# Where the softmax denominators' transposes, the mask weights and the mask transfers stand in a layer's iteration

## The chip, the cores and the metric

The kernel runs on one core of a Trainium2 chip. The metric is the device time of one execution in microseconds (us). The core has five engines with a queue of instructions each: TensorE (PE, matrix products; its weight loads are listed as PEld), VectorE (DVE), ScalarE (ACT), GpSimd (POOL) and SyncE (SP, here only the issuer of DMA transfers). Each works through its queue in order; semaphores tie the queues together.

## The reference

Eight sequences of 256 positions with 128 channels go through three residual layers: a layer of attention with gated experts (the "FFN"), a delta-rule layer, and the first layer once more with the same weights. The change touches the first and third:

```
q, k   = x Wq, x Wk                        16 heads of 64
v      = per head, the two best of 8 experts' x Wv, weighted by sigmoid(gate)
attn   = softmax(q k / 8) v                # softmax = exp / denominator
mask_o = one-hot of the two best of 8 output experts, per position and head
res    = sum over heads h and experts e of mask_o[t,h,e] * (attn[t,h] Wo[e])
x      = x + 0.5 * res
```

## The kernel before

One sequence is one item. An item passes three stages, and one turn of the loop (an iteration) works on the `front` stage of item i+2, the `attend` stage of item i+1 and the `output` stage of item i side by side. The table FFN_ORDER, built from BETWEEN and AFTER, sets the order of the steps; every engine walks the same table and issues its own part of each step. `scores k` (k = 0 to 7) and `values g` (g = 0 to 3) are the attention; BETWEEN[k] stands behind `scores k`, AFTER[k] behind the `values` that may follow.

The steps that matter here, for one item:

- `values 3` (PE L1220, L1225) ends the sums of exponentials; ACT copies them to `den` (L1011).
- `denT`: PE turns `den` (two 128x128 transposes, L1273) into a bank of PSUM.
- `weights`: DVE takes the reciprocal (L911), multiplies it with the item's output mask `masko` (L914), and transposes the product into `maskT` (L917). SP then issues four DMAs that spread `maskT` to `maskP` (L526). POOL makes the block products `bdo` from `maskP` in four instructions of 8 blocks each (L659).
- `keep`: DVE copies the next item's mask to `masko` (L937). `v`: DVE transposes the mixed values (L943), without which `values 0` can't start. `aT`: DVE transposes the attention's output (L920).
- `omix0`, `omix1`: PE multiplies `aT` with `bdo` (L1284, 32 small products in each). `omix0` needs two of POOL's four instructions and `aT`, `omix1` all four. ACT copies the result to `yT` (L1065).

In the kernel before, `denT`, `weights` and their transfers belong to the `output` stage and stand behind `scores 0` of the iteration after the one whose `values 3` made `den`. The order around the boundary is: ... `values 3`, `vmix2`, `mT`, `vmix3`, `normalize`, next iteration: `scores 0`, `v`, `denT`, `weights`, `keep`, `scores 1`, `xT`, `aT`, `scores 2`, `low`, `gate`, `pv0`, `values 0`, `top 0`, `omix0`, `pv1`, `top 1`, `scores 3`, `qk 0`, `omix1`, ... (An engine skips the steps in which it has no part. `scores` 0, 1 and 2 lie ahead of `values 0`, `scores 3` between `pv1` and `qk 0`.) `top 0` and `top 1` are DVE work on the gates (L847 to L853); `qk 0` is a projection on PE whose low part DVE takes (L880) behind `top 1`.

In each of the two phases (first and third layer) six iterations have all three stages. The seventh output comes in a turn without `front` work ("drain"), the eighth in a turn that has `output` alone ("tail").

Of the kernel before, what the change touches and what calls it, by code (L numbers as in the profile page):

```python
# [19 lines left out]
ALU = mybir.AluOpType  # L20
# [3 lines left out]
B, L, C = 8, 256, 128  # L24
P = 128
# [26 lines left out]


NG, GH = 4, 4
BETWEEN = {0: ["v", "denT", "weights", "keep"], 1: ["xT", "aT"], 2: ["low", "gate", "pv0"], 3: [("qk", 0), "omix1"],
           4: [("qk", 2)], 5: [("shift", 1), ("qk", 4)], 6: [("shift", 3), ("qk", 6)], 7: [("shift", 5), ("qk", 7), "vmix0"], 8: [("shift", 7)]}
AFTER = {2: [("top", 0), "omix0", "pv1", ("top", 1)], 3: [("top", 2), ("qk", 1)],
         4: [("shift", 0), ("top", 3), "mix", "res", ("qk", 3)],
         5: [("shift", 2), "pvT", ("qk", 5)], 6: [("shift", 4)],
         7: [("shift", 6), "vmix1", "stats"], 8: ["vmix2", "mT", "vmix3", "normalize"]}  # L60
STAGE_OF = {"denT": "output", "weights": "output", "aT": "output", "res": "output", "keep": "attend", "hold": "attend", "v": "attend", "stats": "norm", "normalize": "norm"}
STAGE_OF.update({f"omix{j}": "output" for j in range(2)})
FFN_ORDER = [("attend", "hold")]
for k in range(9):
# [134 lines left out]
def build(nc, hid, conv_w, dWq, dWk, dWv, dWb, dWg, norm_w, dWo, fWq, fWk, fWv, fWs, fWd, fWo, out):  # L199
    with ExitStack() as ctx:  # L200
# [302 lines left out]
        @block.sync  # L503
        def _(sp):
            sp.dma_start(x[:, 0:NT, :], hid[0:1].rearrange("b (n p) c -> p (b n) c", p=P)).then_inc(first_in, 16)
            sp.dma_start(wst[:, 0:8, :], fWq.rearrange("h d c -> (h d) c").rearrange("(n p) c -> p n c", p=P)).then_inc(Wqk_in, 16)
            sp.dma_start(wst[:, 8:16, :], fWk.rearrange("h d c -> (h d) c").rearrange("(n p) c -> p n c", p=P)).then_inc(Wqk_in, 16)
            sp.dma_start(wost[:, :, :], fWo.rearrange("e f d -> f e d")).then_inc(Wo_in, 16)
            sp.dma_start(x[:, NT:B * NT, :], hid[1:B].rearrange("b (n p) c -> p (b n) c", p=P)).then_inc(hid_in, 16)
            sp.dma_start(convw[:, :], conv_w).then_inc(dw_in, 16)  # L510
            sp.dma_start(normw[:, :], norm_w.unsqueeze(0).to_broadcast([P, DV])).then_inc(dw_in, 16)
            at = 0
            for w in (dWq, dWk, dWv, dWg, dWb):
                sp.dma_start(dW[:, at:at + w.shape[1]], w).then_inc(dw_in, 16)
                at += w.shape[1]
            sp.dma_start(dWo_sb[:, :], dWo).then_inc(dw_in, 16)

            def ffn_turn(phase):
                def turn_of(jobs, i, norm, front, attend, output, part=None):
                    if output is not None and (part is None or "weights" in part):  # L520
                        n = output + phase * B
                        sp.wait_ge(maskT_ready, n + 1)
                        if n:
                            sp.wait_ge(bdo_ready, 4 * n)
                        for j in range(GH):
                            sp.dma_start(maskP[32 * j:32 * j + 32, :, :], maskT[j::GH, :, :]).then_inc(maskP_in, 16)  # L526
# [13 lines left out]
        def _(pool):  # L540
# [93 lines left out]
            def ffn_turn(phase):  # L634
                def turn_of(jobs, i, norm, front, attend, output, part=None):
                    for stage, what in FFN_ORDER:
                        if part is not None and what not in part:
                            continue
                        if attend is not None and what == "hold":
                            pool.wait_ge(xlo_ready, attend + (phase * B + 1))  # L640
                            turn(pool, jobs, "ST01", i)
                            pool.sem_inc(keys_free, 1)
                            pool.tensor_copy(keyh[:, :], xTh[:, :])
                            pool.tensor_copy(keyl[:, :], xTl[:, :]).then_inc(keys_held, 1)
                        elif norm is not None and what == "stats":
                            pool.wait_ge(var_ready, norm + (2 * phase * B + 1))
                            pool.tensor_tensor(rstd[:, :], vare[:, :], neg_half16[:, 0:NT], ALU.pow).then_inc(rstd_ready, 1)
                        elif stage == "front" and front is not None:
                            if what == "mix":
                                pool.wait_ge(mixT_ready, front + (phase * B + 1))  # L650
                                for j in range(0, NL, 8):
                                    pool.tensor_tensor(mix_rows[:, j:j + 8, :, :],  # L652
                                                       mixT[:, :, j:j + 8].rearrange("p h l -> p l h").unsqueeze(2).to_broadcast([P, 8, 4, H]),
                                                       own_half[:, :].unsqueeze(1).unsqueeze(3).to_broadcast([P, 8, 4, H]),
                                                       ALU.mult).then_inc(bdv_ready, 1)
                        elif output is not None and what == "weights":
                            pool.wait_ge(maskP_in, 16 * GH * (output + (phase * B + 1)))
# [11 lines left out]
        def _(dve):  # L669
# [164 lines left out]
            def ffn_turn(phase):  # L834
                def turn_of(jobs, i, norm, front, attend, output, part=None):
# [53 lines left out]
                    def front_step(what):  # L889
# [12 lines left out]
                        elif name == "shift":  # L902
                            head_max(2 * c)
                            head_max(2 * c + 1)

                    def output_step(what):
                        if what == "weights":

                            b = jobs.bank("denT")
                            filled(dve, jobs, "denT", i)  # L910
                            step.link(dve.reciprocal(rden[:, :].rearrange("p (n g j) -> p n g j", n=NT, g=NG),  # L911
                                                     bank[b][:, 0:L].rearrange("p (n j c) -> p n c j", n=NT, j=GH)[:, :, 0:NG, :]))
                            dve.sem_inc(free[b], 1)
                            step.link(dve.tensor_tensor(maskw[:, :, :].rearrange("p e (n h) -> p n h e", n=NT), masko[:, :, :, :],  # L914
                                                        rden[:, :].rearrange("p (n h) -> p n h", n=NT).unsqueeze(3).to_broadcast([P, NT, H, E]),
                                                        ALU.mult))
                            dve.transpose(maskT[:, :, :], maskw[:, :, :]).then_inc(maskT_ready, 1)  # L917
                        elif what == "aT":
                            for half in range(2):
                                last = dve.transpose(aT[:, :, 32 * half:32 * half + 32], attnT[:, half, :, :])  # L920
                            last.then_inc(aT_ready, 1)
# [6 lines left out]
                    for stage, what in FFN_ORDER:  # L928
# [3 lines left out]
                            front_step(what)  # L932
                        elif stage == "output" and output is not None:
                            output_step(what)
                        elif attend is not None and what == "keep":

                            step.link(dve.tensor_copy(masko[:, :, :, :], mask[:, :, 1, :, :]))  # L937
# [184 lines left out]
        def _(pe):  # L1122
# [32 lines left out]
            def ffn_turn(phase):  # L1155
                def turn_of(jobs, i, norm, front, attend, output, part=None):
# [108 lines left out]
                            done(last, "mT")  # L1265

                    def output_step(what):
                        if what == "denT":
                            pe.wait_ge(den_ready, output + (phase * B + 1))
                            pe.sem_inc(free[7], 1)  # L1270
                            o = out_of("denT")
                            for t in range(NT):
                                last = pe.transpose(o[:, P * t:P * t + P], den[:, P * t:P * t + P], ident[:, :])  # L1273
                            done(last, "denT")
                        elif what[0:4] == "omix":
                            j = int(what[4])
                            if j == 0:
                                pe.wait_ge(aT_ready, output + (phase * B + 1))
# [17 lines left out]
                    for stage, what in FFN_ORDER:  # L1296
# [7 lines left out]
                        elif stage == "attend" and attend is not None:  # L1304
# [4 lines left out]
                            elif name == "values":  # L1309
                                if c == 0:  # L1310
                                    pe.wait_ge(v_ready, attend + (phase * B + 1))
                                attended(c)
                    if front is not None and (part is None or "mT" in part):

                        all_moved(pe, jobs, [f"qk{c}" for c in range(NPAIR)] + ["mT"], i)
# [161 lines left out]
```

## Time and profile before

| | |
|---|---|
| median of 3 runs | 1258.22 us (1256.47 to 1261.33) |
| the profiled execution | 1251.16 us, of it 1249.4 us span between the first and the last instruction |
| PE busy | 1085.1 us, 87% of the span |
| DVE, ACT, POOL busy | 815.5, 537.8, 270.9 us |
| mean granted TensorE clock | 0.929 |

Busy time counts instructions that run, not those that wait. The granted clock is 1.00 at 2.4 GHz; a mean between 0.5 and 1.00 says that a part of the stretch ran at 1.2 GHz. In a timeline row, the bracket at the end is the idle time of that engine just before the row, and what ended it; "issue" there means that the profile shows nothing the engine waited for.

### The profile page before, as it was taken

How to read it: one execution, taken by the hardware profiler on the slowest of the kernel's cores; microseconds unless marked ns; L12 is line 12 of the kernel's file. 1: busy time of each engine (PE TensorE's matmuls, PEld its weight loads, DVE VectorE, ACT ScalarE, POOL GpSimd, SP SyncE). 2: the span in 40 equal slices, each digit the busy share in tenths (PEclk: the TensorE clock that was granted, in tenths of full speed). 3: DMA queues.
4: the chain of work that ended last, by engine and by line, in shares of the span. 5: the costliest groups of instructions: out<-in, count | busy, mean ns of one | idle time of the engine just before them, and what ended most of it. 6: DMA issues, size and time to landing. Idle time of an engine off the chain costs nothing.

```text
span 1249.4 us, 32014 instructions
## 1 busy us (share of the span) xinstructions
PE 1085.1 (87%) x13914; PEld 832.7 (67%) x13914; DVE 815.5 (65%) x1474; ACT 537.8 (43%) x1088; POOL 270.9 (22%) x273
## 2 busy tenths in 40 slices
PE   5788989898998985788898987888989898898985
PEld 4666767676676764677777766666767676676763
DVE  5877767786877732566666664676857786876721
ACT  3344454554544443233333331345454554454442
POOL 6212122223132112111111101112222213122111
PEclk8799989998998998899999996898989998998988
DMA  3000000000000000000000000000000000000001
GB/s 97 1 1 6 1 6 2 5 2 5 6 1 6 2 6 6 1 3 3 3 3 3 3 3 1 2 1 6 2 5 2 6 4 3 6 2 6 2 5 39
DMA packets 12457, 8.23 MB, mean 7 GB/s; under 512 B 2976, under 2 KB 12320, under 8 KB 12320
## 3 DMA queue, kind: packets, MB, share of 16 engines
q1 hardware_dynamic: 11504, 5.79, 1.7%
q8 instruction: 112, 1.84, 0.6%
q10 hardware_dynamic: 816, 0.39, 0.1%
q14 instruction: 25, 0.20, 0.1%
HBM read 3.04 MB, written 1.05 MB: 3 GB/s over the span
## 4 chain that ended last, share of the span: by engine, by line
PE 60%; DVE 24%; issue 9%; POOL 3%; ACT 2%; DMA 1%; SPq 0%; DVEq 0%; POOLq 0%; ACTq 0%
PE bank L1220 7%; PE bank L1367 6%; DVE negm L886 6%; PE bank L1255 5%; DVE pvT L874 5%; PE bank L1196 4%; PE bank L1204 4%; PE bank L1205 3%; PE bank L1207 3%; PE bank L1206 3%; PE bank L1225 3%; DVE qkl L880 3%; PE bank L1180 3%; PE bank L1284 2%; PE bank L1187 2%
## 5 line engine op out<-in xcount | busy, mean ns | idle before, releaser
L1001 ACT ACTIVATE PT<-bank 128x512 f32<-128x512 f32 x256 | 153.1, 599 | 118.2 <-PE bank L1207 116.6
L886 DVE TENSOR_REDUCE negm<-bank 128x2 f32<-128x512 f32 x256 | 165.4, 692 | 47.4 <-PE bank L1196 47.3
L880 DVE TENSOR_TENSOR qkl<-bank,qkh 128x512 fp32r<-128x512 f32 x128 | 88.3, 689 | 116.8 <-ACT qkh L1014 116.3
L659 POOL TENSOR_TENSOR bdo<-maskP,own 128x512 f32<-128x512 f32 x64 | 102.2, 1625 | 264.5 <-DMA maskP<-maskT 264.5
L652 POOL TENSOR_TENSOR bdv<-mixT,own_half 128x512 f32<-128x512 f32 x64 | 84.4, 1349 | 266.0 <-DVE mixT L870 266.0
L1014 ACT ACTIVATE qkh<-bank 128x512 fp32r<-128x512 f32 x128 | 76.5, 598 | 140.0 <-PE bank L1189 136.5
L1220 PE MATMUL bank<-PT,v 128*32 128x256 f32 x2048 | 123.8, 382 | 1.6 <-ACT PT L1001 1.6
L1196 PE MATMUL bank<-xTh,qkh 128*128 128x256 f32 x512 | 101.8, 313 | 22.3 <-DVE negm L886 21.2
L1204 PE MATMUL bank<-qkh,keyh 128*128 128x512 f32 x256 | 118.7, 464 | 0.0
L1196 PEld LDWEIGHTS bank<-xTh,qkh 128*128 128x128 f32 x512 | 78.1, 199 | 50.3 <-issue 37.3
L1284 PE MATMUL bank<-bdo,aT 128*64 128x64 f32 x1024 | 49.9, 270 | 69.2 <-issue 52.2
L1007 ACT ACTIVATE attn<-bank 128x256 f32<-128x256 f32 x128 | 68.6, 641 | 96.0 <-PE bank L1220 90.4
L943 DVE STREAM_TRANSPOSE v<-vm 128x2048 f32<-128x2048 f32 x16 | 72.2, 4515 | 53.7 <-ACT vm L1040 53.7
L1205 PE MATMUL bank<-qkl,keyh 128*128 128x512 f32 x256 | 103.3, 404 | 0.0
L1207 PE MATMUL bank<-nmT,sel 128*128 128x512 f32 x256 | 103.1, 403 | 0.0
L1206 PE MATMUL bank<-qkh,keyl 128*128 128x512 f32 x256 | 102.8, 401 | 0.0
L1284 PEld LDWEIGHTS bank<-bdo,aT 128*64 128x64 f32 x1024 | 45.2, 180 | 79.3 <-issue 76.8
L1220 PEld LDWEIGHTS bank<-PT,v 128*32 128x32 f32 x2048 | 60.4, 109 | 53.5 <-issue 15.2
L1065 ACT ACTIVATE yT<-bank 64x256 f32<-64x256 f32 x128 | 50.1, 391 | 102.6 <-PE bank L1284 101.4
L1187 PE MATMUL bank<-xTh,Gh 128*128 128x256 f32 x256 | 80.9, 316 | 9.8 <-DVE qkl L880 9.8
L1189 PE MATMUL bank<-xTh,Gl 128*128 128x256 f32 x256 | 75.8, 296 | 0.0
L1188 PE MATMUL bank<-xTl,Gh 128*128 128x256 f32 x256 | 75.7, 296 | 0.0
(218 smaller groups left out, 2070.0 us busy)
## 6 DMA issues: line engine op xcount, KB each, us to landing
maskP<-maskT SPq DMA_DIRECT2D x64, 32.0 KB, 1.9
x<-L_attn_hidden_states SPq DMA_DIRECT2D x1, 896.0 KB, 8.8
out<-x SPq DMA_DIRECT2D x1, 896.0 KB, 4.8
bdv<-L_ffn_Wq SPq DMA_DIRECT2D x1, 512.0 KB, 5.0
bdv<-L_ffn_Wk SPq DMA_DIRECT2D x1, 512.0 KB, 7.2
bdv<-L_ffn_Wv ACTq DMA_DIRECT2D x1, 256.0 KB, 5.8
bdv<-L_ffn_Wo SPq DMA_DIRECT2D x1, 256.0 KB, 7.7
x<-L_attn_hidden_states SPq DMA_DIRECT2D x1, 128.0 KB, 2.7
```

The source lines that it names most:

```text
L659: pool.tensor_tensor(bdo[:, j:j + 8, :, :], maskP[:, :, j:j + 8].rearrange("p e l -> p l e").unsqueeze(2).to_broadcast([P, 8, 8, E]), own4 ...
L880: dve.tensor_tensor(qkl[:, c, :, :], bank[b][:, :].rearrange("p (a t) -> p a t", a=2), qkh[:, c, :, :].bitcast(F32), ALU.subtract).then_in ...
L886: dve.tensor_reduce(negm[:, :, h], bank[b][:, :].rearrange("p (n j) -> p n j", n=NT), X, ALU.max, negate=True).then_inc(free[b], 1)
L1001: act.activation(PT[:, slot:slot + 2, t, :], read(f"ST{c}{t}")[:, :].rearrange("p (a i) -> p a i", a=2), ACT.Exp, scale=DH ** -0.5).then_i ...
L1187: pe.matmul(oa, Gh[:, h, :], xTh[:, :], start=True, stop=False)
L1196: last = pe.matmul(o[:, L * t:L * t + L], qkh[:, c, a, P * t:P * t + P], xTh[:, :], start=True, stop=True)
L1204: pe.matmul(o[:, :], keyh[:, tj], qh, start=True, stop=False)
L1205: pe.matmul(o[:, :], keyh[:, tj], ql, start=False, stop=False)
L1206: pe.matmul(o[:, :], keyl[:, tj], qh, start=False, stop=False)
L1207: done(pe.matmul(o[:, :], sel[:, c, :], nmT[:, :, :].rearrange("p a i -> p (a i)"), start=False, stop=True), f"ST{c}{t}")
L1220: last = pe.matmul(o[32 * j:32 * j + 32, L * half:L * half + L], v[:, H * tj + h, 32 * half:32 * half + 32], PT[:, h % 8, tj, :], start=(t ...
L1284: last = pe.matmul(o[heads(s), DH * k:DH * k + DH], aT[:, l, :], bdo[:, l, :, :].rearrange("p m e -> p (m e)"), start=True, stop=True)
```

## The change

`denT` and `weights` become steps of the `attend` stage and stand at the end of the item's own iteration, `denT` behind `vmix3` and `weights` behind `normalize`. POOL's part of `weights`, the block products, becomes a step of its own, `blocks`, at the place where `weights` was. The four DMAs go with `weights`; the instructions are the same ones, in number and shape.

```
-BETWEEN = {0: ["v", "denT", "weights", "keep"], ...
+BETWEEN = {0: ["v", "blocks", "keep"], ...
...
-         7: [("shift", 6), "vmix1", "stats"], 8: ["vmix2", "mT", "vmix3", "normalize"]}
-STAGE_OF = {"denT": "output", "weights": "output", "aT": "output", ...
+         7: [("shift", 6), "vmix1", "stats"], 8: ["vmix2", "mT", "vmix3", "denT", "normalize", "weights"]}
+STAGE_OF = {"denT": "attend", "weights": "attend", "blocks": "output", "aT": "output", ...
...
(SP)
-                    if output is not None and (part is None or "weights" in part):
-                        n = output + phase * B
+                    if attend is not None and (part is None or "weights" in part):
+                        n = attend + phase * B
                         sp.wait_ge(maskT_ready, n + 1)
...
(POOL)
-                        elif output is not None and what == "weights":
+                        elif output is not None and what == "blocks":
                             pool.wait_ge(maskP_in, 16 * GH * (output + (phase * B + 1)))
...
(DVE: the body of "weights" unchanged, now called output_weights)
+                        elif attend is not None and what == "weights":
+                            output_weights()
...
(PE: the body of "denT" unchanged, its count now that of attend)
+                            elif what == "denT":
+                                pe.wait_ge(den_ready, attend + (phase * B + 1))
```

PE's queue at the boundary of two iterations, before: the last step of one (`vmix3`, from pvT and bdv), `scores 0` of the next in banks 4 and 5, then `denT`, and the first product of `scores 1`.

```order
L1255 MATMUL bank1<-pvT,bdv 64x64 x15
L1204 MATMUL bank4<-qkh,keyh 128x512 [waits keys_held,free2,free4,free1,free0]
L1205 MATMUL bank4<-qkl,keyh 128x512
L1206 MATMUL bank4<-qkh,keyl 128x512
L1207 MATMUL bank4<-nmT,sel 128x512
L1204 MATMUL bank5<-qkh,keyh 128x512 [waits free5]
L1205 MATMUL bank5<-qkl,keyh 128x512
L1206 MATMUL bank5<-qkh,keyl 128x512
L1207 MATMUL bank5<-nmT,sel 128x512
L1273 MATMUL bank0<-ident,den 128x128 [waits den_ready,free0]
L1273 MATMUL bank0<-ident,den 128x128
L1204 MATMUL bank4<-qkh,keyh 128x512 [waits free4]
```

The same place in the changed kernel (its lines are three higher here, `denT` is L1314):

```order
L1258 MATMUL bank0<-pvT,bdv 64x64 [waits bdv_ready,free0]
L1258 MATMUL bank0<-pvT,bdv 64x64 x15
L1314 MATMUL bank1<-ident,den 128x128 [waits den_ready,free1]
L1314 MATMUL bank1<-ident,den 128x128
L1207 MATMUL bank4<-qkh,keyh 128x512 [waits keys_held,free2,free4,free0,free1]
L1208 MATMUL bank4<-qkl,keyh 128x512
```

`denT` has moved ahead of `scores 0`, eight products earlier. Banks 0 and 1 have changed sides throughout; `denT` still takes the bank that `vmix2` had, one step before `vmix3`.

DVE's queue at the same boundary, before: `normalize` (xn), `v`, the three instructions of `weights`, `keep`, `aT`.

```order
L704 TENSOR_SCALAR xn<-x,mean,rstd 128x128 [waits rstd_ready]
L704 TENSOR_SCALAR xn<-x,mean,rstd 128x128
L943 STREAM_TRANSPOSE v<-vm 128x64x32 [waits free6,free1,free0]
L911 RECIPROCAL rden<-bank0 128x32 [waits full0]
L914 TENSOR_TENSOR maskw<-masko,rden 128x32x8 [waits dve_step]
L917 STREAM_TRANSPOSE maskT<-maskw 128x256 [waits dve_step]
L937 COPY masko<-mask 128x256
L920 STREAM_TRANSPOSE aT<-attn 128x32x32 [waits dve_step]
```

The same place in the changed kernel:

```order
L704 TENSOR_SCALAR xn<-x,mean,rstd 128x128 [waits rstd_ready]
L704 TENSOR_SCALAR xn<-x,mean,rstd 128x128
L910 RECIPROCAL rden<-bank1 128x32 [waits full1]
L913 TENSOR_TENSOR maskw<-masko,rden 128x32x8 [waits dve_step]
L916 STREAM_TRANSPOSE maskT<-maskw 128x256 [waits dve_step]
L946 STREAM_TRANSPOSE v<-vm 128x64x32 [waits free6,free0,free1]
L940 COPY masko<-mask 128x256
L921 STREAM_TRANSPOSE aT<-attn 128x32x32 [waits dve_step]
```

The three instructions of `weights` have moved ahead of `v`, which now stands behind the wait for `denT` (full1). The queues of SP, POOL and ACT hold the same instructions in the same order as before.

## Rows read from the trace of the kernel before

**Rows 1.** Waits: engine, line, who ended them; us in total, times, longest us.

```profile
POOL bdo L659 <- DMA maskP<-maskT: 264.5, 16, 29.1
...
PE bank L1284 <- issue: 52.2, 14, 4.7
...
PE bank L1284 <- POOL bdo L659: 17.0, 3, 8.2
```

**Rows 2.** Windows of two iterations: length; PE, PEld, DVE, ACT, POOL busy; PEclk; DMA.

```profile
116.72:120.06 3.34, 0.00 (x0) 0.03 (x1) 3.24 (x4) 0.34 (x1) 3.34 (x3) 0.94 0.00 0
120.06:126.12 6.06, 6.06 (x48) 4.70 (x48) 2.18 (x2) 3.35 (x7) 3.43 (x2) 0.75 0.01 3
...
163.43:172.19 8.76, 8.76 (x75) 5.80 (x73) 8.51 (x10) 5.78 (x12) 0.00 (x0) 1.00 0.05 16
172.19:176.26 4.07, 0.00 (x1) 0.03 (x1) 3.93 (x5) 0.34 (x1) 3.53 (x3) 0.76 0.00 1
176.26:183.20 6.94, 6.94 (x49) 5.20 (x49) 0.45 (x1) 3.34 (x7) 2.97 (x2) 0.65 0.00 0
183.20:220.50 37.30, 36.10 (x440) 28.34 (x440) 27.73 (x47) 18.08 (x33) 6.69 (x7) 1.00 0.01 2
```

**Rows 3.** Timeline of POOL: bdv and bdo products, three stretches.

```profile
139.11 5.30 POOL L652 TENSOR_TENSOR bdv<-mixT,own_half 128x512 f32<-128x512 f32 x4 [15.62 <-DVE mixT L870]
...
172.73 6.50 POOL L659 TENSOR_TENSOR bdo<-maskP,own 128x512 f32<-128x512 f32 x4 [14.52 <-DMA maskP<-maskT]
...
397.52 3.15 POOL L659 TENSOR_TENSOR bdo<-maskP,own 128x512 f32<-128x512 f32 x2 [14.06 <-DMA maskP<-maskT]
```

**Rows 4.** Timeline of DVE around the boundary and behind it.

```profile
126.93 0.69 DVE L880 TENSOR_TENSOR qkl<-bank,qkh 128x512 fp32r<-128x512 f32 x1 [4.65 <-ACT qkh L1014]
...
142.85 4.46 DVE L874 STREAM_TRANSPOSE pvT<-pv 128x2048 f32<-128x2048 f32 x1
...
162.27 4.52 DVE L943 STREAM_TRANSPOSE v<-vm 128x2048 f32<-128x2048 f32 x1 [3.73 <-ACT vm L1040]
166.68 0.32 DVE L911 RECIPROCAL rden<-bank 128x32 f32<-128x32 f32 x1
...
167.81 0.45 DVE L917 STREAM_TRANSPOSE maskT<-maskw 128x256 f32<-128x256 f32 x1
...
168.46 2.37 DVE L920 STREAM_TRANSPOSE aT<-attn 128x1024 f32<-128x1024 f32 x2
...
174.98 1.73 DVE L853 SCALAR_TENSOR_TENSOR gdif<-gsel,gdif 128x512 f32<-128x512 f32 x1
184.00 0.69 DVE L880 TENSOR_TENSOR qkl<-bank,qkh 128x512 fp32r<-128x512 f32 x1 [7.29 <-ACT qkh L1014]
...
482.99 0.36 DVE L911 RECIPROCAL rden<-bank 128x32 f32<-128x32 f32 x1 [8.09 <-PE bank L1273]
```

**Rows 5.** Timeline of PE: scores 0, values 0, and denT in the tail.

```profile
161.47 0.50 PE L1204 MATMUL bank<-qkh,keyh 128*128 128x512 f32 x1
...
169.39 1.93 PE L1220 MATMUL bank<-PT,v 128*32 128x256 f32 x32
...
482.47 0.41 PE L1273 MATMUL bank<-ident,den 128*128 128x128 f32 x2 [0.61 <-ACT den L1011]
```

**Rows 6.** Timeline of ACT: the copy of the denominators.

```profile
158.92 0.42 ACT L1011 ACTIVATE den<-bank 128x256 f32<-128x256 f32 x1
```

**Rows 7.** Windows of omix1, pv0, scores, qk 0 at full clock: two, and all four's sum.

```profile
112.97:113.92 0.95, 0.95 (x4) 0.19 (x2) 0.93 (x1) 0.72 (x2) 0.00 (x0) 1.00 0.00 0
...
125.32:126.12 0.80, 0.80 (x7) 0.66 (x5) 0.00 (x0) 0.60 (x1) 0.00 (x0) 1.00 0.00 0
sum 4.77, PE 4.77 PEld 3.46 DVE 2.72 ACT 3.66 POOL 0.00; mean PE 1.19 PEld 0.86 DVE 0.68 ACT 0.92 POOL 0.00
```

**Rows 8.** Windows of the twelve full iterations from denT to denT: their sum.

```profile
sum 677.28, PE 619.57 PEld 471.51 DVE 492.45 ACT 330.66 POOL 159.79; mean PE 51.63 PEld 39.29 DVE 41.04 ACT 27.55 POOL 13.32
```

**Rows 9.** Windows of the two drains from values 0 to omix1: their sum.

```profile
sum 24.53, PE 15.35 PEld 10.68 DVE 8.50 ACT 7.60 POOL 11.24; mean PE 7.67 PEld 5.34 DVE 4.25 ACT 3.80 POOL 5.62
```

More of the change, by code:

```diff
@@ L54 @@
 NG, GH = 4, 4
-BETWEEN = {0: ["v", "denT", "weights", "keep"], 1: ["xT", "aT"], 2: ["low", "gate", "pv0"], 3: [("qk", 0), "omix1"],
+BETWEEN = {0: ["v", "blocks", "keep"], 1: ["xT", "aT"], 2: ["low", "gate", "pv0"], 3: [("qk", 0), "omix1"],
            4: [("qk", 2)], 5: [("shift", 1), ("qk", 4)], 6: [("shift", 3), ("qk", 6)], 7: [("shift", 5), ("qk", 7), "vmix0"], 8: [("shift", 7)]}
@@ L59 @@
          5: [("shift", 2), "pvT", ("qk", 5)], 6: [("shift", 4)],
-         7: [("shift", 6), "vmix1", "stats"], 8: ["vmix2", "mT", "vmix3", "normalize"]}
-STAGE_OF = {"denT": "output", "weights": "output", "aT": "output", "res": "output", "keep": "attend", "hold": "attend", "v": "attend", "stats": "norm", "normalize": "norm"}
+         7: [("shift", 6), "vmix1", "stats"], 8: ["vmix2", "mT", "vmix3", "denT", "normalize", "weights"]}
+STAGE_OF = {"denT": "attend", "weights": "attend", "blocks": "output", "aT": "output", "res": "output", "keep": "attend", "hold": "attend", "v": "attend", "stats": "norm", "normalize": "norm"}
 STAGE_OF.update({f"omix{j}": "output" for j in range(2)})
@@ L904, in front_step, with output_weights @@
                             head_max(2 * c + 1)
-                    def output_step(what):
[L907 to L918, printed above, removed]
+                    def output_weights():
+                        b = jobs.bank("denT")
+                        filled(dve, jobs, "denT", i)
+                        step.link(dve.reciprocal(rden[:, :].rearrange("p (n g j) -> p n g j", n=NT, g=NG),
+                                                 bank[b][:, 0:L].rearrange("p (n j c) -> p n c j", n=NT, j=GH)[:, :, 0:NG, :]))
+                        dve.sem_inc(free[b], 1)
+                        step.link(dve.tensor_tensor(maskw[:, :, :].rearrange("p e (n h) -> p n h e", n=NT), masko[:, :, :, :],
+                                                    rden[:, :].rearrange("p (n h) -> p n h", n=NT).unsqueeze(3).to_broadcast([P, NT, H, E]),
+                                                    ALU.mult))
+                        dve.transpose(maskT[:, :, :], maskw[:, :, :]).then_inc(maskT_ready, 1)
+                    def output_step(what):
+                        if what == "aT":
                             for half in range(2):
@@ L1267, in output_step @@
                     def output_step(what):
[L1268 to L1275, printed above, removed]
+                        if what[0:4] == "omix":
                             j = int(what[4])
@@ L1312, in turn_of @@
                                 attended(c)
+                            elif what == "denT":
+                                pe.wait_ge(den_ready, attend + (phase * B + 1))
+                                pe.sem_inc(free[7], 1)
+                                o = out_of("denT")
+                                for t in range(NT):
+                                    last = pe.transpose(o[:, P * t:P * t + P], den[:, P * t:P * t + P], ident[:, :])
+                                done(last, "denT")
                     if front is not None and (part is None or "mT" in part):
```

## The prediction, made before the change was run

> **What bounds the kernel now.** I read the waits first, since PE is busy 87% of the span and the question is what fills its gaps. The reader should look there for PE's line L1284, the products with `bdo`: PE idles 52.2 us ahead of it in 14 places, and 17.0 us more in three, mostly in the two tails [rows 1]. POOL itself stands 264.5 us waiting for the transfers that feed these products [rows 1]. Then I cut two iterations into windows at `denT`, at the end of `values 0`, at `omix0` and at `omix1` [rows 2]. From `denT` to the end of `values 0` (8.76 us) PE is busy throughout at clock 1.00; then it stands still for 3.34 us in the one iteration and 4.07 us in the other; and the stretch from `omix0` to `omix1`, where PE is busy without a break, takes 6.06 and 6.94 us at a mean clock of 0.75 and 0.65. From `omix1` on the clock is back at 1.00 for 37.30 us. So the stop costs twice, once as idle time and once as slow products behind it.
>
> What ends the stop is labelled "issue", so it has to be found. In the second iteration POOL starts its four products at 172.73 and needs 6.50 us [rows 3]; two of them, all that `omix0` asks for, are done at about 172.73 + 3.25 = 175.98, and `omix0` starts at 176.26 [rows 2]. `aT`, the other input, is ready at 168.46 + 2.37 = 170.83 [rows 4], before PE arrives at 172.19. So the block products end the wait, and before them comes the chain `v`, `weights`, transfers, POOL, one behind the other: `v` holds DVE from 162.27 to 166.68, `maskT` ends at 168.26, and 4.47 us later POOL begins [rows 3, 4].
>
> **The change, part by part.** Nothing is added or removed: two transposes, three DVE instructions and four transfers per item stand elsewhere. Following the second iteration:
>
> `denT` now starts where `scores 0` did, at 161.47 [rows 5]. `den` is ready at 158.92 + 0.42 = 159.34 [rows 6], so PE doesn't wait for it, and the two transposes cost PE what they cost before. In the tail the reciprocal begins 0.52 us after `denT` (482.47 to 482.99) [rows 4, 5]; so here at 161.99. From reciprocal to the end of `maskT` it takes 168.26 - 166.68 = 1.58 us [rows 4]: `maskT` is done at 163.57, 4.69 us earlier than before. The four transfers go with it; SP has nothing else to issue meanwhile, and the way from `maskT` to POOL's start stays at 4.47 us: 168.04. Nothing is queued ahead of the block products on POOL, which stood idle 14.52 us before them [rows 3].
>
> POOL's first two products now run beside DVE's transposes. The price of a pair lies between 2 x 1.33 = 2.65 us (as the four `bdv` products of 5.30 us, the last of which runs beside the transpose `pvT`, 4.46 us long and no slower than `v` with 4.52) and 3.25 us (as now) [rows 3, 4]. They are done at 170.7 to 171.3. PE arrives at 172.19, so 0.9 to 1.5 us are to spare, and the stop is gone.
>
> What is queued behind the moved wait: DVE now waits for `denT` ahead of `v`. `v` starts when `weights` ends, about 163.5 instead of 162.27, 1.2 us later; it ends at 168.0, and PE asks for it at 169.39 [rows 4, 5]. The margin of 1.4 us hides it; without that cover each us would be one of PE's. `aT` loses the 1.2 us but no longer has the 1.58 us of `weights` ahead of it: it ends at about 170.5 instead of 170.83.
>
> Then the gates' chain on DVE, `top 0` and `top 1`. It doesn't move with PE. It ended 4.65 us before DVE's next work became possible in the first iteration and 7.29 us before it in the second [rows 4]. With the gains that follow from the next paragraph (3.34 + 6.06 - 4.77 = 4.63 and 4.07 + 6.94 - 4.77 = 6.24 us) that leaves 0.02 and 1.05 us, plus the 0.3 us by which `aT` is earlier. It just fits, and POOL's products end earlier beside this chain than before. I cost it at nothing, with a bound of 1 us an iteration above.
>
> The stretch from `omix0` to `omix1` at full clock is the sum of its four parts elsewhere at clock 1.00: 4.77 us [rows 7]. An iteration is then 8.76 + 4.77 + 37.30 = 50.83 us, and the twelve of them 610.0 us instead of 677.28 [rows 8]: 67.3 us less.
>
> The Trainium skill, "TensorE: Matmul & The Clock Gate", section "HAM oscillation — how this bites in real kernels", says that a stop which recurs in a loop drops the array's clock anew each time, and that work after it pays. The trace agrees with its 0.65 and 0.75 behind each stop [rows 2].
>
> The two drains take 24.53 us together from `values 0` to `omix1` [rows 9]. Without `gate` and `pv0` (some 2 x 0.95 us [rows 7]) PE comes to `values 0` about 1.9 us sooner, so there the late `v` shows: 1.9 - 1.4 = 0.5 us of wait. With `values 0` at 172.19 - 169.39 = 2.80 us, and `omix0` and a pair of `scores` at 4.77 - 0.95 - 0.80 = 3.02 us (`pv1` and `qk 0` are missing [rows 7]), a drain takes 6.3 us: 24.53 - 12.6 = 11.9 us less for both.
>
> The tails keep their wait: there `denT`, `weights`, transfers and products follow `values 3` with nothing between, in either order. Nothing gained, nothing lost.
>
> **The sum.** 67.3 + 11.9 = 79.2 us. The profiled execution's 1251.16 us become 1172.0 us. The median of the runs shown is 7.06 us above the profiled execution. An iteration of the second kind costs (4.07 + 6.94) - (3.34 + 6.06) = 1.6 us more than one of the first [rows 2], all of it in and behind the stop, so a part of these 7 us may be stops of the longer kind, and go with them; the rest would stay. I put the forecast between 1172.0 and 1258.22 - 79.2 = 1179.0, at 1176 us.
>
> **The rivals.**
>
> *The clock stays low.* If something other than the stop lowers the clock there, only the idle time goes: 52.2 us less the 1.0 us of `v` in the drains, so 1200 us. For it: the stretch lies behind `omix0`'s many small products. Against it: `omix1` with the same products, ahead of the 37.30 us, runs at 1.00 [rows 2, 7]. 7 in 100.
>
> *DVE becomes the bound.* If the gates' chain comes 1 to 2 us late each iteration, because POOL's products slow its two-input instructions as L853 shows (1.73 us for 512 elements, where L880 with as many takes 0.69 [rows 4]), PE waits at `qk 0`'s low part and 12 to 24 us of the gain are lost: 1184 to 1200 us. For it: a remainder of 0.02 us in the first iteration. Against it: the products start 4.7 us earlier and are out of the way for the end of the chain. 8 in 100.
>
> *POOL's products hold up DVE's transposes*, which ends on the other side. Now `aT` stands beside POOL's work, before it did not. If a product and a transpose exclude each other, `aT` waits for up to four products, 6.5 us, and ends at 177.0; `omix0` starts there, after 176.26 as now, and the clock falls as now. From a delay of 5.7 us on (176.26 - 170.5) the change costs time; at 6.5 us it is 0.8 us in the iterations of the second kind and, reckoned from 120.06 in the first kind, 1.5 us: 14 us in twelve, 1265 us. Against it: `pvT` beside a `bdv` product [rows 3, 4]. 4 in 100.
>
> The Trainium skill, "SBUF — State Buffer", section "Who interferes with whom", has the rule for this: a VectorE instruction with two inputs in SBUF contends with a GpSimd one that reads SBUF, and one with at most one input outside the two-port modes doesn't. By it the transposes go free, and 1172.0 us stands, while the gates' two-input instructions are the ones at risk. The trace agrees as far as L853 with 1.73 us and `pvT` with 4.46 us go [rows 4].
>
> *The transfers don't move.* If SP or POOL held the earlier `maskT` back behind other work, the stop would stay and the time be that of now, about 1251 to 1258 us. Against it: POOL's 14.52 us idle [rows 3] and SP's empty queue. 2 in 100.
>
> **How the numbers follow.** The forecast as worked out has 79 in 100; its own range is 1164 to 1188: from 8 us below the sum, a choice, about as far as one execution stands from the median here, to 9 us above 1179.0, which is a DVE chain that comes 0.75 us late twelve times. With the clock and DVE cases up to 1204 the range is 1162 to 1204. A difference of under 0.5% (6 us) can't be told from none in this kernel. Faster: 79 + 7 + 8 = 94 in 100; the same: 2 of the unmoved transfers, and 1 of a milder lock; slower: 3.
>
> **What would show it.** In the changed profile: PE's wait at L1287 (`omix0`, now three lines lower) gone but for the three of the tails; granted clock 1.00 from `omix0` to `omix1`, and that stretch at 4.8 us; `denT` to `denT` at 50.8 us; `v` beginning some 1.2 us later behind `scores 0`; POOL's start some 4.5 us behind `maskT`, unchanged; DVE's idle time ahead of the first `qkl` near 0 to 1 us. A PE wait at `values 0` would show `v` late; one at `qk 1` the gates' chain; a clock under 1.00 behind a short stop the first rival. The prediction is wrong if transposes beside POOL's products take longer than 4.5 and 1.2 us, or if the way from `maskT` to POOL grows by more than 1.5 us.

## The result, and the profile after

The changed kernel takes 1184.45 us (median of 4 runs, 1178.2 to 1193.32) where the kernel before, run beside it, takes 1257.35 (4 runs): a ratio of 0.944, interval 0.940 to 0.948. That is 5.6% faster (72.9 us between the medians), and inside the range. Its profiled execution took 1178.2 us, with a span of 1176.5 us and a mean granted clock of 0.956 instead of 0.929.

First the waits of the changed kernel, columns as in [rows 1]:

```profile
POOL bdo L659 <- DMA maskP<-maskT: 192.8, 16, 28.1
...
PE bank L1199 <- DVE negm L886: 20.9, 32, 3.3
PE bank L1280 <- POOL bdo L659: 16.8, 3, 8.1
PE bank L1190 <- DVE qkl L880: 9.8, 16, 1.5
```

L1280 holds the products with `bdo` now. (The prediction's last paragraph called the line L1287, which is wrong: they moved up by four lines, not down by three.) The 52.2 us that PE stood ahead of them in 14 places have no row any more; the three places of 16.8 us are left as they were.

Then windows of the second iteration: `denT` to `omix0`, `omix0` to `omix1`, `omix1` to the next `denT`; columns as in [rows 2].

```profile
159.07:169.73 10.66, 10.66 (x87) 7.22 (x83) 9.97 (x9) 6.92 (x14) 4.82 (x4) 1.00 0.04 14
169.73:174.43 4.70, 4.70 (x52) 3.67 (x48) 4.05 (x6) 3.71 (x8) 0.78 (x1) 1.00 0.00 0
174.43:209.78 35.35, 34.13 (x431) 26.79 (x430) 26.59 (x46) 16.90 (x31) 6.68 (x7) 1.00 0.01 2
```

PE is busy throughout from `denT` to `omix1`, and the stretch behind `omix0` takes 4.70 us at clock 1.00 where it took 6.06 and 6.94. (`scores 0` stands behind `denT` now, so the first window holds it and the third doesn't: the one is 2 us longer for that, the other shorter.) All twelve full iterations, `denT` to `denT`, the first, the last and the sum:

```profile
108.37:159.07 50.70, 49.51 (x564) 37.68 (x560) 40.66 (x60) 27.54 (x52) 12.31 (x11) 1.00 0.01 4
...
1072.52:1123.26 50.74, 49.49 (x564) 37.67 (x560) 38.95 (x49) 27.53 (x52) 11.65 (x10) 1.00 0.01 4
sum 608.25, PE 593.82 PEld 452.02 DVE 483.80 ACT 330.41 POOL 146.24; mean PE 49.49 PEld 37.67 DVE 40.32 ACT 27.53 POOL 12.19
```

They take 69.0 us less than the 677.28 of [rows 8]. What happens inside the second one shows in the timelines. DVE, at the boundary and up to the first `qkl`:

```profile
159.55 0.36 DVE L910 RECIPROCAL rden<-bank 128x32 f32<-128x32 f32 x1 [3.40 <-PE bank L1314]
...
160.72 0.45 DVE L916 STREAM_TRANSPOSE maskT<-maskw 128x256 f32<-128x256 f32 x1
161.09 4.44 DVE L946 STREAM_TRANSPOSE v<-vm 128x2048 f32<-128x2048 f32 x1
165.43 1.00 DVE L940 COPY masko<-mask 128x256 f32<-128x256 f32 x1
166.46 2.37 DVE L921 STREAM_TRANSPOSE aT<-attn 128x1024 f32<-128x1024 f32 x2
...
169.89 1.17 DVE L848 TENSOR_TENSOR gdif<-gate,gmax 128x512 f32<-128x512 f32 x1
...
173.26 0.69 DVE L853 SCALAR_TENSOR_TENSOR gdif<-gsel,gdif 128x512 f32<-128x512 f32 x1
175.24 0.69 DVE L880 TENSOR_TENSOR qkl<-bank,qkh 128x512 fp32r<-128x512 f32 x1 [1.28 <-ACT qkh L1017]
```

POOL's block products, and PE's `values 0` and `omix0` in the same iteration, then in the first drain:

```profile
164.91 5.60 POOL L659 TENSOR_TENSOR bdo<-maskP,own 128x512 f32<-128x512 f32 x4 [9.10 <-DMA maskP<-maskT]
```

```profile
167.00 1.93 PE L1223 MATMUL bank<-PT,v 128*32 128x256 f32 x32
...
169.73 1.15 PE L1280 MATMUL bank<-bdo,aT 128*64 128x64 f32 x32
...
419.25 1.93 PE L1223 MATMUL bank<-PT,v 128*32 128x256 f32 x32 [0.58 <-DVE v L946]
...
422.37 1.15 PE L1280 MATMUL bank<-bdo,aT 128*64 128x64 f32 x32 [0.33 <-DVE aT L921]
...
425.50 1.15 PE L1280 MATMUL bank<-bdo,aT 128*64 128x64 f32 x32
```

`maskT` ends at 160.72 + 0.45 = 161.17, POOL starts 3.74 us later, and half of its 5.60 us is over at about 167.7. `aT` ends at 168.83. PE arrives at 169.73 and finds both: no bracket. In the drain, which is two steps shorter for PE, it waits 0.58 us for `v` and 0.33 us for `aT`.

Iterations (69.0 us) and drains (10.9 us, below) make 79.9 us, but the profiled execution is only 73.0 us shorter. The rest is given back elsewhere: the start, up to the first `scores 0`, took 108.56 us instead of 106.00, and the middle of the delta layer, which the change doesn't touch, 5.5 us more; what lies around that middle took 1.1 us less. The middle is taken up behind the experiments.

### The profile page after: what moved, and what is told of

The parts are those of the page before. It is cut to its first block, busy times and chain, and to the rows that moved or that the text cites. A ratio compares the mean times of both kernels' runs of the same rounds, so it can differ in the third digit from the quotient of the medians.

```text
span 1176.5 us, 32012 instructions
## 1 busy us (share of the span) xinstructions
PE 1067.3 (91%) x13914; PEld 818.3 (70%) x13914; DVE 809.2 (69%) x1474; ACT 538.0 (46%) x1088; POOL 257.9 (22%) x273
## 3 DMA queue, kind: packets, MB, share of 16 engines
HBM read 3.04 MB, written 1.05 MB: 3 GB/s over the span
## 4 chain that ended last, share of the span: by engine, by line
PE 63%; DVE 25%; issue 5%; POOL 3%; ACT 2%; DMA 1%; SPq 0%; DVEq 0%; POOLq 0%; ACTq 0%
PE bank L1223 7%; PE bank L1370 7%; DVE negm L886 6%; PE bank L1258 6%; DVE pvT L874 6%; PE bank L1199 4%; PE bank L1207 4%; PE bank L1210 4%; PE bank L1209 4%; PE bank L1208 4%; DVE qkl L880 3%; PE bank L1228 3%; PE bank L1183 3%; PE bank L1190 2%; POOL vm L627 2%
## 5 line engine op out<-in xcount | busy, mean ns | idle before, releaser
L659 POOL TENSOR_TENSOR bdo<-maskP,own 128x512 f32<-128x512 f32 x64 | 88.7, 1418 | 192.8 <-DMA maskP<-maskT 192.8
L1207 PE MATMUL bank<-qkh,keyh 128*128 128x512 f32 x256 | 111.1, 434 | 0.0
L1208 PE MATMUL bank<-qkl,keyh 128*128 128x512 f32 x256 | 100.7, 394 | 0.0
L1258 PEld LDWEIGHTS bank<-pvT,bdv 64*64 64x64 f32 x2048 | 65.6, 136 | 14.1 <-issue 9.7
L1258 PE MATMUL bank<-pvT,bdv 64*64 64x64 f32 x2048 | 74.5, 223 | 0.0
L874 DVE STREAM_TRANSPOSE pvT<-pv 128x2048 f32<-128x2048 f32 x16 | 70.6, 4413 | 0.0
```

What stands on the lines that cost most here:

```text
L874: dve.transpose(pvT[:, :, :].rearrange("p l d -> p d l"), pv[:, :, :, :, :].rearrange("p n e x d -> p d (n e x)")).then_inc(pvT_ready, 1)
L1207: pe.matmul(o[:, :], keyh[:, tj], qh, start=True, stop=False)
L1208: pe.matmul(o[:, :], keyh[:, tj], ql, start=False, stop=False)
L1258: last = pe.matmul(o[r, DH * k:DH * k + DH], mix_rows[r, 8 * j + k, :, :].rearrange("p m h -> p (m h)"), pvT[r, 8 * j + k, :], start=True, ...
```

## The experiments

The ratios stand against runs of the kernel before on the same chip. The theory: `omix0` waits for POOL's products, which are late because `weights` stands behind `v` on DVE, and the stop alone lowers the clock of the products behind it. Rivals: the clock falls there anyway; `denT` on PE is what counts; other sides of the banks help; the margin is smaller than it looks, because DVE becomes the bound.

**The changed kernel again**, unaltered.

> The changed kernel once more, beside the next three. Theory (the stop ahead of omix0 and the slow clock behind it are what went away): iterations of 50.7 us from denT to denT as before, time 1178 to 1190 us. What the profile of the change left open is that the start and the delta layer took some 7 us longer than in the kernel before, in stretches with a lower granted clock. If that belongs to the execution and not to the change, those stretches are elsewhere or missing in this profile; if it belongs to the change (bank sides), they stand at the same places.

1179.95 us (6 runs), ratio 0.9405 (0.936 to 0.945). The twelve iterations take 50.68 to 50.73 us each, and the first `denT` comes at 104.56 instead of 108.37 us: the longer start belonged to the first execution, not to the kernel.

**POOL late by one, two and four products.** The first products are made twice, with the same values, ahead of the step `blocks` in every turn that has an `attend` stage (n = 1, 2, 4):

```
                         elif output is not None and what == "blocks":
                             pool.wait_ge(maskP_in, 16 * GH * (output + (phase * B + 1)))
+                            if attend is not None:
+                                for j in range(0, 8 * n, 8):
+                                    step.link(pool.tensor_tensor(bdo[:, j:j + 8, :, :], ...
```

> The changed kernel with one more block product on POOL ahead of the four (the first one made twice), in every turn that has attention: about 1.4 us of delay. Theory: two products were ready 2.1 us before PE came to omix0, so the delay fits into the margin, iterations stay at 50.7 us and the time at that of the changed kernel. Rival (DVE's share of the contention bounds the iteration: the gates' chain had only 1.3 us to spare): the chain is slowed and iterations get 0.5 to 1 us longer, 6 to 12 us in all.

One: 1177.13 us, 0.9385 (0.933 to 0.944), iterations of 50.68 to 50.73 us, no stop. The delay of 1.4 us lies in the margin.

> The same with two more products, about 2.8 us of delay: 0.7 to 1.5 us beyond the margin. Theory: PE stops 0.7 to 1.5 us ahead of omix0 in the twelve full iterations. If the clock falls with any stop, each costs 1.3 us or more on top (16 to 25 us and more in all beyond the idle time); if a short stop leaves the clock at 1.00, the iterations are longer by the stop alone, 51.4 to 52.2 us, 8 to 18 us in all. Rival (something else than the wait for the block products made the iteration long): nothing changes.

Two: 1193.51 us, 0.952 (0.946 to 0.957). PE now stops 0.97 to 1.07 us ahead of each `omix0`, and the iterations take 51.74 to 51.82 us. Windows of the stop and of the stretch behind it, and the stretch behind a drain's stop of 2.05 us:

```profile
169.98:170.98 1.00, 0.00 (x1) 0.03 (x1) 0.97 (x2) 0.35 (x1) 1.00 (x2) 1.00 0.00 0
170.98:175.68 4.70, 4.70 (x48) 3.67 (x48) 4.56 (x5) 3.27 (x7) 3.46 (x2) 1.00 0.00 0
...
429.61:432.74 3.13, 3.13 (x40) 2.44 (x40) 2.84 (x5) 1.88 (x5) 2.69 (x3) 1.00 0.02 5
```

In the iterations the products behind run at clock 1.00, so these stops cost what they last and nothing more. That isn't so for every short stop: in the second drain of this run 2.19 us were followed by 4.53 us at a mean clock of 0.66, for the work that took 3.13 us in the first. DVE is nearly always busy in both stretches of the iteration, beside POOL, without being late for PE.

> The same with four more products, about 5.6 us of delay, which undoes what the moved transfers gave. Theory: PE stops 3.5 to 5 us ahead of omix0, the clock falls behind it, iterations are back at 55 to 58 us and the time at 1245 to 1270 us. Rival (the gain came from the order on DVE, the bank sides or the denominators' place, not from when the block products are ready): most of the gain stays, time under 1210 us.

Four: 1271.97 us, 1.016 (1.009 to 1.022). The same two windows:

```profile
178.52:183.03 4.51, 0.00 (x1) 0.03 (x1) 4.37 (x5) 0.38 (x1) 4.43 (x4) 0.88 0.00 0
183.03:190.36 7.33, 7.33 (x49) 5.49 (x49) 2.17 (x2) 3.34 (x7) 3.42 (x2) 0.61 0.00 0
```

A stop of 4.51 us, and behind it 7.33 us at a mean clock of 0.61 for what takes 4.70 at 1.00. With `denT`, weights, transfers and queue as in the changed kernel, late block products alone bring back the time before, and some more, since this stop is longer than the 3.34 and 4.07 us of [rows 2]. (`aT`, the other input, is ready at 177.56 us there, 5.5 us before `omix0` starts.)

**The kernel before, with its stop filled.** 28 products whose result is not used stand ahead of `omix0` on PE; the block products come as late as before.

```
                             j = int(what[4])
+                            o = out_of(what)
+                            if j == 0 and attend is not None:
+                                for _ in range(28):
+                                    pe.matmul(o[:, 0:L], Gh[:, 0, :], xTh[:, :], start=True, stop=True)
```

> The kernel before, with 28 products on PE that nobody uses (256 columns each, 0.12 us each at full clock, 3.4 us) written into omix0's bank ahead of its waits, in all turns with attention. PE then works through what was the stop; the block products come no sooner. Theory (the stop itself lowers the clock): stretches from omix0 to omix1 at clock 1.00 and 4.8 us, iterations of 54 to 55 us, 24 us less in twelve and about 3 us in the drains: near 1230 us, ratio 0.98. Rival (the clock falls because of omix0's many small products, whatever stands before them): the clock stays at 0.65 to 0.75 behind the filler, time as before.

The timeline of PE in the first iteration, and a window of the stretch behind `omix0` (L1287 here) in the second:

```profile
115.97 3.58 PE L1280 MATMUL bank<-xTh,Gh 128*128 128x256 f32 x28
...
119.49 1.15 PE L1287 MATMUL bank<-bdo,aT 128*64 128x64 f32 x32
```

```profile
173.79:178.50 4.71, 4.71 (x49) 3.68 (x49) 2.14 (x2) 3.27 (x7) 3.41 (x2) 1.00 0.01 3
```

`omix0` starts about as late as it did (12.21 and 12.28 us behind `denT` in the first two iterations, 12.10 and 12.83 before), but the stretch behind it has the clock 1.00 and takes 4.71 us. The iterations' sum falls by 21.9 us, to 655.4 (24 expected): this is the price of the low clock, less what PE still waits for the products behind the filler (0.66 to 1.49 us in five of the twelve). The rival that the many small products lower it falls. The kernel's time falls by less: 1248.2 us, 0.994 (0.991 to 0.998), where 1230 was expected, because the delta layer's middle became 19.4 us longer (and what lies around it 4.6 us shorter). A second execution of this kernel, and one more of the kernel before, were profiled to see whether that repeats.

> The kernel before once more, for its profile alone. Open is why the time fell by 5 us less than the iterations did. Theory (the delta layer, whose instructions are the same in all these kernels, takes 367 to 385 us as its clock falls in one execution or another): in this profile too it is as likely to be over as under 374 us. Rival (the delta layer is longer whenever the attention before it ran without stops): it is at 367 to 371 us again, as in the one profile of this kernel.

> The kernel before with the filler products ahead of omix0 once more, for its profile alone. Its first profile had iterations shorter by 21.9 us in all but a delta layer of 385 us, so that little of it showed in the time. Theory (chance of the execution): the delta layer is nearer 375 us here. Rival (it follows from an attention without stops, or from the filler): 380 us and more again.

Before: 1246.88 us, delta middle 219.13 (219.94 in the first). Filled: 1244.74 us, delta middle 240.94 (239.33 in the first). The filler's difference repeats, so it seems to follow from the program and not from the execution.

**The kernel before, with DVE's order alone changed**: `denT` and `weights` ahead of `v`, in the same iteration as before.

```
-BETWEEN = {0: ["v", "denT", "weights", "keep"], ...
+BETWEEN = {0: ["denT", "weights", "v", "keep"], ...
```

> The kernel before with a change of order alone: denT and weights stay in the next iteration, but stand ahead of v instead of behind it. maskT is then ready 2.7 us sooner and v 3.1 us later. Theory (all that counts is when the block products are ready against PE, with v as the price): values 0 waits about 0.5 us for v, omix0 0 to 0.5 us for the products, the clock stays up; iterations of 51.2 to 51.8 us, 62 to 70 us less, 1188 to 1196 us. Rival (the place of denT on PE, ahead of scores 0, is what makes the change work): v is so late that PE stops 2 us and more, and less than half of the gain is there, over 1220 us.

1198.71 us (6 runs), 0.956 (0.951 to 0.961), and iterations of 51.75 to 52.71 us, both a little above the ranges expected. PE in the second iteration:

```profile
169.12 1.93 PE L1220 MATMUL bank<-PT,v 128*32 128x256 f32 x32 [0.45 <-DVE v L943]
...
172.49 1.15 PE L1284 MATMUL bank<-bdo,aT 128*64 128x64 f32 x32 [0.57 <-issue]
```

Three quarters of the gain (4.4 of 5.6 to 6%) come from the order of four DVE instructions. What is left to the move across the iteration's boundary is 1.6 us in this iteration (52.28 us against 50.69). Of that 1.0 us are the two short stops of 0.45 and 0.57 us, since `denT` comes one `scores` pair later than in the changed kernel. Another 0.4 us are at `qk 1`: PE waits 0.83 us for DVE's `qkl` there instead of 0.40, because the gates' chain, with 1.75 us for L849 beside POOL's products, leaves DVE no pause ahead of it. In eight of the twelve iterations the wait ahead of `omix0` (0.54 to 0.63 us) is not for the products but for `aT`, behind the late `v`.

**`denT` alone moved**, to where the changed kernel has it; `weights` stays behind `v`.

```
-BETWEEN = {0: ["v", "denT", "weights", "keep"], ...
+BETWEEN = {0: ["v", "weights", "keep"], ...
...
+         7: [("shift", 6), "vmix1", "stats"], 8: ["vmix2", "mT", "vmix3", "denT", "normalize"]}
```

> Half of the change: the denominators' transposes on PE move to the end of their own iteration, while DVE's weights, the transfers and the block products stay where they were, behind v. Theory: DVE comes to weights only when v is done, 3 us after the old denT already, so nothing is gained or lost: iterations of 55.5 to 57.7 us, time within 0.5% of the kernel before. Rival (PE's denT between scores 0 and scores 1 held something up): some of the gain, 10 us or more.

1256.58 us (10 runs), 0.9999 (0.996 to 1.004): nothing. An input that comes early is worth nothing while the instruction that takes it stands behind another.

**The changed kernel with its banks on the sides of before**, since the two sides alternate and one step fewer ahead of `scores 0` swaps them.

```
-FFN_BANKS, side = {}, 0
+FFN_BANKS, side = {}, 1
```

> The changed kernel with banks 0 and 1 on the sides that they had in the kernel before (the first of the alternating steps starts on bank 1). Theory: the sides change nothing; iterations of 50.7 us, time that of the changed kernel, 1178 to 1190 us. Rival (the changed sides cost the start and the delta layer the 7 us that the forecast missed): 1172 to 1178 us, with the start and the delta layer as long as in the kernel before.

1179.24 us, 0.938 (0.932 to 0.944), iterations of 50.63 to 50.70 us, delta middle 228.67. The sides don't make the gain, and with them put back the delta layer's middle is no shorter.

**The changed kernel with `qk 1` one step later**, so that DVE's low part of `qk 0` isn't asked for right away; the changed kernel waits 0.40 us there in each iteration.

```
-           4: [("qk", 2)], 5: ...
+           4: [("qk", 1), ("qk", 2)], 5: ...
-AFTER = {2: [...], 3: [("top", 2), ("qk", 1)],
+AFTER = {2: [...], 3: [("top", 2)],
```

> The changed kernel with qk 1 behind scores 4 instead of ahead of it, a try at the largest wait that is left in an iteration beside DVE's maxima: 0.40 us in which PE waits at qk 1 for DVE to free qk 0's bank. Theory (PE is the bound and any wait taken away shortens the iteration): 50.3 us an iteration, 5 us less in all, 1174 to 1178 us, ratio 0.936 against the kernel before. Rival (DVE's maxima and pvT bound that stretch, so the wait moves on): 50.7 us or more, no change.

1166.14 us (6 runs), 0.929 (0.926 to 0.933): the best of all, faster than both kernels, and below the 1174 to 1178 us expected. PE's wait for `qkl` falls from 9.8 us in 16 places to 2.0 us in two, and the iterations take 50.20 to 50.25 us, 0.46 less each. These 5.5 us are shown to be the edit's; the other 8 of the 14 us between this median and 1179.95 are not (a delta middle shorter by 3 us is part of them).

**The delta layer moved in time.** The changed kernel, with the products made twice in the first layer's tail only, so that the delta layer begins some 6 us later behind the same iterations.

```
+                            if attend is None and phase == 0:
+                                for j in range(0, 8 * 4, 8):
+                                    step.link(pool.tensor_tensor(bdo[:, j:j + 8, :, :], ...
```

> The changed kernel with the four block products made twice in the first layer's tail alone, where PE waits for them: the delta layer begins about 5.5 us later, and nothing in it is changed. The delta layer's middle (the same 4250 products on PE) took 219.9 and 219.1 us in two profiles of the kernel before, 225.4 and 224.0 in two of the changed one, 239.3 and 240.9 in two of the filler's, at mean clocks from 0.98 to 0.88. Theory (what sets it is when the delta layer begins against the clock's changes): here it is off the changed kernel's 224 to 225 us by more than those pairs differ, 2 us. Rival (it belongs to the program that surrounds it, not to the time of its start): 224 to 225 us again, and a time 5.5 us over the changed kernel's.

1186.26 us, 0.947 (0.943 to 0.951); the middle takes 225.82 us. The middle is about as long as in the changed kernel, so beginning that much later didn't change it.

**What the delta layer takes.** Its middle (first to last of eight copies `bdo<-bdo`, L785) holds the same instructions in every kernel, yet its length differs. In the windows, kernel before and kernel after, with two turns of the latter:

```profile
541.98:761.92 219.94, 193.89 (x4250) 154.94 (x4246) 138.92 (x429) 79.87 (x216) 39.72 (x24) 0.98 0.01 3
```

```profile
506.40:731.80 225.40, 203.01 (x4250) 162.33 (x4246) 139.07 (x429) 80.09 (x216) 39.73 (x24) 0.93 0.01 3
...
537.79:575.92 38.13, 36.59 (x630) 28.77 (x628) 19.56 (x64) 11.53 (x31) 5.34 (x3) 0.72 0.01 2
575.92:606.20 30.28, 27.54 (x622) 22.14 (x619) 19.28 (x64) 11.42 (x31) 5.34 (x3) 1.00 0.01 3
```

The filled kernel and the one with `qk 1` later:

```profile
531.62:770.95 239.33, 213.21 (x4251) 170.22 (x4250) 139.97 (x429) 79.89 (x216) 39.76 (x24) 0.89 0.01 3
```

```profile
497.35:718.38 221.03, 199.11 (x4250) 159.16 (x4245) 138.86 (x430) 80.02 (x216) 39.76 (x24) 0.95 0.01 3
```

DVE, ACT and POOL are busy equally long in all of them, within 1.4 us; only PE's busy time grows, as its clock falls. In the changed kernel one turn ran at 0.72, its neighbour at 1.00, and that turn is 7.85 us longer. So a part of what the attention gains is given back by the clock of a layer that was not edited: 4.0 to 6.3 us between the two kernels' four profiles (219.13 and 219.94 before; 225.40 and 223.99 after).

Whether the missing stops cause it is not shown, though most of the other profiles lean that way. Where the attention stops for about 1 us or more ahead of every `omix0`, the middle takes 219.60 us (two late products) and 217.62 us (four), as in the kernel before. Where it stops less or not at all, it takes 221.03 to 228.67 us, and with the filler 239.33 and 240.94. Against it stands the run with `denT` alone moved: all stops are left, and its middle took 226.42 us, in an execution of 1266.38 us. Nor is the longer time at one place: in the second profile of the changed kernel the first turn is long, with 34.6 us, and not the second. The runs of the changed kernel differ by up to 20 us (1173.47 to 1193.32), so chance isn't ruled out for 4 to 6 us, though the three pairs of one kernel differ by 0.8 to 1.6 us only. What decides it stays open; neither the sides of the banks of before nor a later start brought 219 us back.

## Why the prediction was right, step by step

**What ends the stop.** Right, and shown from three sides: late block products alone bring the stop back (four products), DVE's order alone removes most of it, and `denT` alone does nothing.

**The stop costs twice.** Right: a filled stop gives clock 1.00 behind it and takes 21.9 us from the iterations. Read in the kernel before, the twelve stops last 43 us together, and the stretches behind them are 25 us longer than 4.70 us each: 68 of the 69.0 us. But the prediction's two kinds of iteration are not all there are: in the sixth a stop of 3.34 us, as short as in the first, is followed by 7.29 us at a mean clock of 0.61. And that a stop which recurs drops the clock each time is too wide: the stops of 1 us recurred twelve times at 1.00, and in the second profile of the kernel before one of 3.33 us was followed by 4.70 us at 1.00.

**The chain.** Reckoned from `denT`'s start, `maskT` ends 161.17 - 159.07 = 2.10 us later, as forecast (163.57 - 161.47). From there to POOL it took 3.74 us instead of 4.47 (the kernel before had 3.80 in its first iteration, where SP issued the four transfers in 2.46 us, and 4.47 in its second, where it took 3.12), and the pair of products about 2.8 us, inside its bounds. So the products are ready 2.0 us ahead of PE, not 0.9 to 1.5. `v` begins 1.83 us behind `scores 0` (161.09 - 159.26) instead of 0.80 (1.03 us later, 1.2 forecast), and ends 1.47 us before PE asks for it (1.4 forecast). `aT` ends 0.9 us before `omix0` starts and not 1.7: the forecast had `keep`'s copy at its old length, and it took 1.00 us beside POOL. The cover held, and in the iterations the missing 0.75 us cost nothing; that was luck, since the forecast had not reckoned with it.

**The gates' chain.** I costed it at nothing with a remainder of 0.02 to 1.05 us, plus 0.3; 1.28 us are left in the second iteration. POOL's products are over by 170.51, and L853 is back at 0.69 us, while L848 met them and took 1.17. The rival "DVE becomes the bound" fell: even with a product more, nothing stopped. It was near, though: with DVE's order alone it showed, by the 0.4 us at `qk 1`.

**The stretch behind `omix0`** takes 4.70 us (4.77 forecast); an iteration 50.69 us (50.83). The gain of the twelve is 69.0 us, 67.3 forecast. `qk 0`'s wait of 0.40 us, which I had kept inside the 37.30 us as a part of the iteration, could be taken away too, as the run with `qk 1` later showed.

**The drains.** From the time PE was ready for `values 0` to `omix1` one takes 425.50 - (419.25 - 0.58) = 6.83 us, the other 6.85 us, so 24.53 - 13.7 = 10.9 us less (11.9 forecast). The wait for `v` was as forecast, 0.58 and 0.38 us. Not seen was that `aT`, behind the longer copy, comes 0.33 and 0.54 us late there, where PE is two steps sooner. The tails kept their waits.

**Locks.** The transposes beside POOL's products took 4.44 and 2.37 us, as long as without [rows 4], so this rival fell. The Trainium skill, "SBUF — State Buffer", "Who interferes with whom", says so too of an instruction with one input, and the copy is where I read it too narrowly: it names copies among the instructions that can enter a two-port mode, in which they and GpSimd's instructions exclude each other for their whole length. The trace agrees as far as the copy's 1.00 us go; that it ran in such a mode no row shows.

**The sum.** The step that was mis-sized is the last one, that all outside iterations and drains keeps its length. The two terms gave 79.9 us (79.2 forecast), but the profiled execution fell by 73.0: 2.6 us for the start of that execution and 5.5 us for the delta layer's middle, less 1.1 us around it. Nor did much of the 7.06 us between median and profiled execution go with the stops, as the choice of 1176 supposed: the changed kernel's median stands 6.25 us above its own profiled execution. 1179.0, the upper end of that choice, would have been the better forecast. That 1184.45 is inside the range is luck in part: the room above 1179.0 was left for a late DVE chain, which didn't come. (The changed kernel again had 1179.95.)

## What to carry to other kernels

A stop labelled "issue" has a cause: compare the ends of every input of the first instruction behind it, and follow the late one back through the order of each queue to the long instruction that it stands behind; here swapping a 1.6 us chain with a 4.4 us transpose was worth three quarters of the whole change. Price such a stop with the clock of the stretch behind it, in every iteration, since equal stops were followed by different clocks, and check in the windows of the unedited parts whether the gain arrives at the end. When a move makes two engines overlap that didn't, go through every instruction in the overlap, the quarter-microsecond copy too.

## What the runs showed of the hardware

- A stop of PE isn't always followed by a lower clock, and its length alone doesn't tell. Behind 0.97 to 1.07 us in the iterations the clock stayed at 1.00, behind 4.51 us it was 0.61. Of two drains in one run, 2.05 us were followed by 1.00 and 2.19 us by 0.66. Behind stops of 3.3 to 3.4 us in the kernel before, the same work took from 6.06 us at 0.75 to 7.46 us at 0.60, and once 4.70 us at 1.00.
- The same 4250 products of the delta layer ran at mean clocks from 0.88 to 0.99 in fourteen profiles, with 217.62 to 240.94 us for the whole. Only one kernel, the one with the filler, stood clear of the others, in both of its profiles; what decides it is open.
- A DVE copy of 128x256 f32 within SBUF takes 0.25 us in the kernel before and 0.97 to 1.08 us in the changed kernel's iterations, where POOL's products run beside it, while transposes there keep their length (4.44 and 2.37 us).
